# Routed attention rebuilt: stationary values, norms folded into the rotary table, gathers issued earlier

**Profiler page.** One profiled execution on the slowest core, in us unless ns is written; L12 is line 12 of the kernel. 1 busy time (PEld: TensorE's weight loads), 2 busy tenths in 40 slices (PEclk: granted clock), 3 DMA queues, 4 the chain that ended last, 5 costly groups with the idle time before them and its releaser, 6 DMA issues. The chain is left out here.

```text
span 1538.3 us, 37891 instructions
## 1 busy us (share of the span) xinstructions
PE 1415.8 (92%) x15238; PEld 1058.6 (69%) x15238; DVE 929.0 (60%) x3525; ACT 711.1 (46%) x1955; POOL 245.0 (16%) x274
## 2 busy tenths in 40 slices
PE   5889999999999999999998985988879989999996
PEld 4667888888888888888887862655734634645544
DVE  5889888665655565655656446767754445445422
ACT  3757778677777774555443541222211221312312
POOL 6785000000000000000000206000041060330202
PEclk9999999999999999999999997999979989999999
DMA  6433122200000000000000103000031040130101
GB/s 194 135 103 123 63 73 89 98 13 9 13 13 12 13 12 9 12 13 12 13 12 6 26 2 117 4 21 18 12 58 29 0 109 0 59 50 0 55 0 55
DMA packets 55749, 63.66 MB, mean 41 GB/s; under 512 B 13984, under 2 KB 49184, under 8 KB 55456
## 3 DMA queue, kind: packets, MB, share of 16 engines
q1 hardware_dynamic: 48160, 41.94, 8.6%
q0 software_dynamic: 7424, 19.41, 5.8%
HBM read 35.10 MB, written 26.23 MB: 40 GB/s over the span
## 5 line engine op out<-in xcount | busy, mean ns | idle before, releaser
L260 PE MATMUL ps_a<-xT,wqkv 128*128 128x128 f32 x2048 | 271.1, 284 | 21.7 <-DVE mx L472 13.4
L433 ACT ACTIVATE prob<-prob,nmx 128x192 f32<-128x192 f32 x512 | 226.5, 444 | 112.0 <-DVE nmx L476 111.8
L260 PEld LDWEIGHTS ps_a<-xT,wqkv 128*128 128x128 f32 x2048 | 246.8, 195 | 33.8 <-issue 20.7
L472 DVE CUSTOM_DVE_ANT_0 prob<-ps_sim,masks 128x192 f32<-128x192 f32 x512 | 151.8, 352 | 112.9 <-issue 112.4
L1666 PE MATMUL fps_g<-fxT,fw 128*128 128x512 f32 x384 | 172.9, 607 | 14.0 <-DVE fz L1808 9.1
L1733 ACT ACTIVATE fgates<-fps_g,fbias 128x512 f32<-128x512 f32 x96 | 62.3, 686 | 245.3 <-PE fps_g L1677 125.4
L1666 PEld LDWEIGHTS fps_g<-fxT,fw 128*128 128x128 f32 x384 | 74.2, 195 | 107.3 <-issue 102.4
L331 PE MATMUL ps_cd<-wo,oT 128*128 128x256 f32 x512 | 129.8, 397 | 10.0 <-issue 9.2
L1677 PE MATMUL fps_g<-fcT,fw 128*128 128x512 f32 x288 | 125.6, 592 | 0.0
L271 PE MATMUL ps_b<-wqkv,xT 128*64 128x256 f32 x1024 | 124.6, 385 | 0.0
L331 PEld LDWEIGHTS ps_cd<-wo,oT 128*128 128x128 f32 x512 | 93.4, 192 | 44.7 <-issue 33.3
(11 more groups left out here) (232 smaller groups left out, 2417.4 us busy)
## 6 DMA issues: line engine op xcount, KB each, us to landing
norm_rows<-h_wqo SPq DMA_DIRECT2D x16, 512.0 KB, 3.1
light_rows<-h_rows SPq DMA_DIRECT2D x16, 512.0 KB, 3.2
out<-fy SPq DMA_DIRECT2D x32, 256.0 KB, 2.1
stage<-light_rows SPq DMA_DIRECT2D x61, 128.0 KB, 2.1
fw<-in_ffn_w SPq DMA_DIRECT2D x1, 2048.0 KB, 9.0
wqkv<-in_wqkv SPq DMA_DIRECT2D x3, 512.0 KB, 4.6
h_wkv<-in_table,idc POOLq DMA_INDIRECT x64, 3.5
h_wkv<-in_heavy_kv_w SPq DMA_DIRECT2D x1, 1024.0 KB, 5.0
```

Of the source, the lines that this page charges most:

```text
L260: i = nc.tensor.matmul(ps[:, m * P:(m + 1) * P], wqkv[:, c, col + m * P:col + (m + 1) * P], xT[:, c, :], start=(c == 0), stop=(c == DC - 1))
L433: i = nc.scalar.activation(prob[:, u, :, h, :], prob[:, u, :, h, :], ACT.Exp, bias=nmx[:, u, h:h + 1], scale=SCALE, accum_out=den[:, at:at ...
L472: i = nc.vector.tensor_tensor_reduce(prob[:, u, :, h, :], seen(e, l), mask, 1.0, -3.4e38, ALU.add, ALU.max, mx[:, u, h:h + 1])
```

**Timings so far.**

| what | before |
|---|---|
| profiled execution, us | 1540.08 (span 1538.3) |
| PE, DVE, ACT, POOL busy over the span, us | 1415.8, 929.0, 711.1, 245.0 |
| `heavy` starts (its first instructions), us | 924.06 |
| first scores matmul of `heavy` starts, us | 948.1 |
| last output row of `heavy` scaled by DVE, us | 1124.31 |
| PE busy and granted clock, 1075 to 1100 us | 21.34 of 25 us, 1.00 |
| PE busy and granted clock, 1100 to 1125 us | 18.55 of 25 us, 0.67 |

**Reference program.**

```python
def _heavy_attn(xq, ctx, scores_kv, gamma, q_w, kv_w, null_kv, out_w, rope_q, rope_k):
    b = xq.shape[0]
    h, dh = (HEADS, DIM_HEAD)                       # 8 heads of 64
    xq = _rmsnorm(xq, gamma)                        # x / max(norm, 1e-12) * sqrt(256) * gamma
    ctx = _rmsnorm(ctx, gamma)
    q = (xq @ q_w).reshape(b, -1, h, dh).transpose(0, 2, 1, 3)
    kv = jnp.einsum('hdi,bni->bhnd', kv_w, ctx)
    k, v = (kv[..., :dh], kv[..., dh:])
    v = v * scores_kv[:, None, :, None]
    q = _apply_rope(rope_q[:, None], q)
    k = _apply_rope(rope_k[:, None], k)
    k = jnp.concatenate([nk, k], axis=2)            # one null key and value a head
    v = jnp.concatenate([nv, v], axis=2)
    sim = jnp.einsum('bhid,bhjd->bhij', q, k) * dh ** (-0.5)
    attn = jax.nn.softmax(sim, axis=-1)
    out = jnp.einsum('bhij,bhjd->bhid', attn, v)
    out = out.transpose(0, 2, 1, 3).reshape(b, -1, h * dh)
    return out @ out_w
```

**Modification.** The norms of the gathered rows are not applied to the rows: their inverse multiplies the rotary table and the gain of the values. All four batches are gathered at the end of `light`, and the sums of squares are taken there by ACT. In `heavy` the values are the stationary operand of their product, so the result comes out transposed; ACT divides the probabilities by their sum (which the exponential accumulates) before they are transposed, and copies the transposed ones out of PSUM. The null values enter in the output projection as one more product. POOL adds the two parts of the rotary turn. The first merges of `ffn` are spread over steps 24 to 33, and their gathers follow the turns on POOL.

```diff
+        h_late = sb("h_late", [P, 4096])
...
+        h_ss = sb("h_ss", [P, B, 2 * (KSEL // P)])
+        LATE = (B - 1) * 2 * (KSEL // P)
+        later_rows = h_late[:, 0:LATE * D].rearrange("p (b s d) -> p b s d", b=B - 1, d=D)
+        later_rope = h_late[:, LATE * D:LATE * (D + DH)].rearrange("p (b s d) -> p b s d", b=B - 1, d=DH)
+        h_rows = [h_rows0[:]] + [later_rows[:, b] for b in range(B - 1)]
+        h_rope = [h_rope0[:]] + [later_rope[:, b] for b in range(B - 1)]
+        h_rooted = top.enter_context(nc.semaphore("h_rooted"))
...
+            def squares(act, b):
+                act.wait_ge(got_rows[b], 16 * 2 * (KSEL // P))
+                if b >= 2:
+                    act.wait_ge(squared, b - 1)
+                for t in range(2 * (KSEL // P)):
+                    i = nc.scalar.activation(junk[:, b % 2 * EB + t, :], h_rows[b][:, t, :], ACT.Square, accum_out=h_ss[:, b, t:t + 1])
+                i.then_inc(squared, 1)
+            def routed(b):
+                e = Extra()
+                e.act_end = lambda act: squares(act, b)
+                return e
...
+                if g >= NT - (B - 1):
+                    return routed(g - (NT - (B - 1)))
...
-                    gather_routed(pool, 0, h_rows0, h_rope0)
+                    for b in range(B):
+                        gather_routed(pool, b, h_rows[b], h_rope[b])
...
+                    squares(act, B - 1)
+                    act.wait_ge(squared, B)
+                    nc.scalar.activation(h_ss[:], h_ss[:], ACT.Sqrt, scale=1.0 / D).then_inc(h_rooted, 1)
...
+            FRONT = ["x0", "x1", "q0", "q1", "k0", "k1", "v0", "tq0", "v1", "tq1", "tk0", "tk1"]
+            AHEAD = [["x0", "x1"], ["q0", "q1"], ["k0"], ["k1"], ["v0", "tq0"], ["v1", "tq1"], ["tk0"], ["tk1"]]
+            def side_names(step):
+                b, i = divmod(step, UB)
+                names = [(n, b + 1) for n in AHEAD[i]] if b + 1 < B else []
+                if step == 2:
+                    names.append(("null", 0))
+                if step == 26:
+                    names.append(("state", 0))
+                if step >= 7 and (step - 7) % HC == 0:
+                    names.append(("out", (step - 7) // HC))
+                return names
+            sides, nth = {-1: [(n, 0, m) for m, n in enumerate(FRONT)]}, {}
+            count = len(FRONT)
+            for step in range(LAST):
+                sides[step] = []
+                for n, b in side_names(step):
+                    sides[step].append((n, b, count))
+                    count += 1
+            for step in sides:
+                for n, b, m in sides[step]:
+                    nth[n, b] = m
...
+            def probs(u):
+                return prob[:, (u // HC) % 2, 2 * (u % HC):2 * (u % HC) + 2, :]
+            def after(engine, m):
+                engine.wait_ge(side_ev[m % 2], m // 2 + 1)
+            def produced(engine, m):
+                engine.wait_ge(side_done[m % 2], m // 2 + 1)
...
+            def pe_side(pe, name, b, m):
+                bank = ps_x[:, m % 2, :]
...
-                    pe.wait_ge(rows_ready, b + 1)
+                    pe.wait_ge(got_rows[b], 16 * 2 * S)
                     for t in range(2 * S):
-                        i = nc.tensor.transpose(ps_x[:, k, t * P:(t + 1) * P], rows[b][:, t, j * P:(j + 1) * P], ident[:])
+                        i = nc.tensor.transpose(bank[:, t * P:(t + 1) * P], rows[b][:, t, j * P:(j + 1) * P], ident[:])
...
+                else:
+                    after(pe, nth["null", 0])
+                    pe.wait_ge(oT_ev, b + 1)
+                    pe.wait_ge(pn_ev, b + 1)
+                    for c in range(HC):
+                        nc.tensor.matmul(bank[:, 0:D], oT[:, c, :], wo[:, c, :], start=(c == 0), stop=False)
+                    i = nc.tensor.matmul(bank[:, 0:D], pnT[:], nvw[:], start=False, stop=True)
+                i.then_inc(side_done[m % 2], 1)
...
+                if name[0] == "v":
+                    produced(act, m)
+                    act.wait_ge(scaled, 1)
+                    i = nc.scalar.activation(val[:, b % 2, j, :, :].rearrange("p h d -> p (h d)"), bank, ACT.Copy,
+                                             scale=vgain[:, b, j:j + 1])
...
+                    def turn(b):
+                        for t in range(2 * S):
+                            pool.wait_ge(turned_done, 2 * S * b + t + 1)
+                            nc.gpsimd.tensor_tensor(qk[:, t].rearrange("p h a d -> p (h a d)"),
+                                                    qk[:, t].rearrange("p h a d -> p (h a d)"),
+                                                    rot[:, t % 2].rearrange("p h a d -> p (h a d)"), ALU.add).then_inc(roped, 1)
+                    for b in range(B):
+                        turn(b)
+                    for b in range(EARLY):
+                        gather_early(b, 0, GT)
...
+                    for step in range(LAST):
+                        if 2 <= step <= UNITS + 1:
+                            u = step - 2
+                            act.wait_ge(pT_done, u + 1)
+                            nc.scalar.copy(probT[:, u % 2].rearrange("p j e q -> p (j e q)"), ps_p[:]).then_inc(pT_ev, 1)
+                        if step < UNITS:
+                            act.wait_ge(max_done, step + 1)
+                            for e in range(2):
+                                h = 2 * (step % HC) + e
+                                i = nc.scalar.activation(prob[:, (step // HC) % 2, h, :], ps_s[:, step % 2, e, 0:SEEN], ACT.Exp,
+                                                         bias=nmx[:, step % 2, e:e + 1], scale=SCALE,
+                                                         accum_out=den[:, (step // HC) % 2, h:h + 1])
+                            i.then_inc(exp_done, 1)
+                        if 1 <= step <= UNITS:
+                            u = step - 1
+                            act.wait_ge(rden_done, u + 1)
+                            for e in range(2):
+                                h = 2 * (u % HC) + e
+                                i = nc.scalar.activation(prob[:, (u // HC) % 2, h, :], prob[:, (u // HC) % 2, h, :], ACT.Copy,
+                                                         scale=rden[:, (u // HC) % 2, h:h + 1])
+                            i.then_inc(norm_done, 1)
+                        if step >= 6 and (step - 6) % HC == 0:
+                            g = (step - 6) // HC
+                            act.wait_ge(pn_done, g + 1)
+                            nc.scalar.copy(pnT[:], ps_s[0:H, step % 2, 0, 512 - P:512]).then_inc(pn_ev, 1)
+                        for n, b, m in sides[step]:
+                            act_side(act, n, b, m)
...
+                    for step in range(LAST):
+                        if step >= 6 and (step - 6) % HC == 0:
+                            g = (step - 6) // HC
+                            pe.wait_ge(norm_done, (g + 1) * HC)
+                            pe.wait_ge(exp_done, min(step - 1, UNITS))
+                            if g:
+                                pe.wait_ge(pn_ev, g)
+                            nc.tensor.transpose(ps_s[0:H, step % 2, 0, 512 - P:512], prob[:, g % 2, :, KSEL], ident[:]
+                                                ).then_inc(pn_done, 1)
...
+                                for n in ("tq0", "tq1", "tk0", "tk1"):
+                                    after(pe, nth[n, b])
+                            if step >= 2:
+                                pe.wait_ge(exp_done, step - 1)
+                            if step >= 8 and (step - 8) % HC == 0:
+                                pe.wait_ge(pn_ev, (step - 8) // HC + 1)
                             for e in range(2):
-                                i = nc.tensor.matmul(ps_s[:, step % 2, e, 0:KSEL + 1],
-                                                     qT[64 * e:64 * e + 64, b % 2, c, s * P:(s + 1) * P],
+                                i = nc.tensor.matmul(ps_s[:, step % 2, e, 0:SEEN], qT[64 * e:64 * e + 64, b % 2, c, s * P:(s + 1) * P],
...
+                        if 2 <= step <= UNITS + 1:
+                            u = step - 2
+                            pe.wait_ge(norm_done, u + 1)
                             if u:
                                 pe.wait_ge(pT_ev, u)
-                            if step >= 7 and (step - 7) % HC == 0:
-                                pe.wait_ge(oT_ev, (step - 7) // HC + 1)
                             for e in range(2):
                                 for j in range(S):
                                     i = nc.tensor.transpose(ps_p[:, (j * 2 + e) * P:(j * 2 + e + 1) * P],
-                                                            prob[:, u % 4, e, j * P:(j + 1) * P], ident[:])
+                                                            probs(u)[:, e, j * P:(j + 1) * P], ident[:])
...
+                        for n, b, m in sides[step][:1]:
+                            if n != "out":
```

(111 more changed lines are left out.)

265 lines of the change are left out of this document (85 added, 180 removed).

**Estimate beforehand.** The prediction saw the stage waiting on a ring of engines, with PE nearly full. Its terms, 14 + 10 - 2 + 5 - 3 = 24 us gained, gave 1508 us, range 1494 to 1523.

**Effect.** The kernel now needs 2.9% less time.

The kernel after takes 1489.2 us (median of four runs, 1488.94 to 1492.46), the kernel before on the same chip 1532.97 us (1529.36 to 1540.41): ratio 0.9713, 95% interval 0.9674 to 0.9752, 43.8 us less.

What follows compares the result with a forecast made beforehand.

Steps and rivals of the forecast that it cites:

- first maximum: Front of the routed-attention stage: without the gathered rows' norm and late gathers, the first score maximum comes about 14 us earlier.
- 24 steps: First 24 steps, also preparing the next batch: PE's projections fill the wait, 37.5 us a batch, 112 us, a gain of 10.
- last eight: Last eight steps of the stage: the ring through ACT binds, 30 us instead of 27.8, a loss of 2.
- drain: End of the stage: loses a transpose, a long DVE chain and the merges; about 10 us, a gain of 5.
- squares on ACT: Last tiles before the stage: the squares taken by ACT may cost 3 us.
- The ring over ACT: Each step: ACT's copy waits for transposes, these for the previous step's normalisation; no step shorter than 3.25 us.
- The rival: Whole stage: PE waits so often in the new ring that its clock falls, costing some 38 us, 1546 us; slower 0.05.

**Why the prediction was wrong.**

**The direction was right, the size was not.** The forecast was 1508 us (range 1494 to 1523), the measurement 1489.2. The forecast's sum was 24 us: first maximum 14 earlier, 24 steps 10 shorter, last eight 2 longer, drain 5 shorter, 3 for squares on ACT. Here a step works on one unit, a pair of heads for 128 queries, and four units make a group, whose output rows are scaled together; the 24 steps run from the first score maximum to the fifth group's output, the last eight from there to the seventh, the drain to the eighth. The traces give 10.4, 21.4, 4.6, 7.5 and 0, and 7.8 in the feed-forward net, which the sum did not hold: 42.5 us. Of the 18.5 us that the forecast fell short, 11.4 lie in the 24 steps and 7.8 in the net; the errors of the other terms cancel but for 0.7.

**The main cause is that PE no longer waits for DVE at the end of each group of four units.** In the kernel before, the transposed heads and their projection used the PSUM banks of the steps' own tiles, so PE stood still twice a group until DVE had emptied a bank: 15.1 us in the 24 steps, with a granted clock of 0.92 over the stretch. Behind one wait of 2.31 us, with a granted clock of 0.67 over the next 4.8 us, four transposes took 1.08 us in place of 0.66 and a projection 3.00 in place of 1.88. With nothing but those two results moved to other banks in the kernel before, the 24 steps fell from 122.3 to 99.6 us, and the whole kernel from 1534.4 to 1508.6 us; in the kernel after the 24 steps take 101.0. Of these 22.8 us, 15.2 are the idle time and 7.6 the same instructions at a clock of 0.97. The Trainium skill, "PSUM — Partial Sum Buffer", section "PSUM bank collisions raise a hardware error", says to guard PSUM with semaphores by bank (and quadrant) and not by address. By that rule PE could not write a product with the values (130 columns) while DVE reads the projection (256), even if the two stood side by side in their bank of 512; no run here tries that, and none shows a collision.

**The step that failed** is "In the first 24, PE's projections fill the wait: I estimate 37.5 us a batch, 112 us, a gain of 10". The 37.5 us stand without terms, and no term of the sum takes up what PE waits for in the kernel before, though the row of the transposed probabilities that was read for the forecast shows 7.2 us of waiting for DVE's copy of the heads over the whole stage. The measured batch is 33.7 us (101.0 over three). In place of the gain of 10 the runs showed that these waits and the clock behind them alone are worth 22.8 us. The waits that the forecast did name, 2.15 and 3.73 us ahead of the scaling of output rows, were DVE's own idle time, and it used them only to price the way to a slower kernel.

**The arithmetic that the change is built around was not where the time was.** The products with the values fell from 33.5 to 22.4 us in the stage, not to half. In the 24 steps they fell by 8.3 us (22.1 to 13.8) and the transposes of the heads (3.1 us) went, but the null values brought back 6.8 us of small products (3.5, 1.9 and 1.4). PE's busy time there fell by 10.3 us in all, while moving the banks alone, with the same instructions, took 7.6 off it by the clock. With each product with the values computed twice in the kernel after, the 24 steps grew by 6.6 us for 9.1 us more work on PE: there PE's work sets most of the pace, and a little slack (4.7 us, then 2.25) takes the rest. What the new arithmetic would give without the banks being freed was not tried.

**The front of the stage: the mechanism was right, the size was off, 10.4 in place of 14 us.** With the norms of batches 1 to 3 left out of the kernel before, the first maximum came 9.6 us earlier. In the kernel after POOL's first rotary addition started 5.1 us after its signal, a cost that the forecast did not have; with one small addition on POOL long before the stage the first maximum came another 9.0 us earlier (6.1 of them inside the stage, 2.9 ahead of it and unexplained) and the kernel took 1479.93 us. The squares on ACT, priced at 3 us, cost nothing that shows: from the rows being given to the stage's first instruction it is 54.7 us before and 54.75 after.

**The last eight steps and the drain.** The ring over ACT, in which ACT's copy waits for PE's transposes and these for ACT's normalisation, came out near the forecast: in five of the eight steps the exponentials start 3.05 to 3.38 us after those of the step before, against the 3.25 forecast. Eight times 3.25 is 26 us; what makes the forecast's 30 of it was not said. The stretch got 4.6 us longer, not 2. The 24 small products for the state of the net (3.66 us) were moved into it out of the drain; the step that holds them took 6.75 us and the next, with an output projection, 5.55. Behind them PE's granted clock was 0.50 from 1051 to 1056 us, though none of its waits just ahead was longer than 1.2 us. The products on PE, and the exponentials on ACT that follow each other around them (start, duration):

```profile
1047.69 3.66 PE L1357 MATMUL hps_x<-fbias,fw 128*128 128x1 f32 x24
...
1048.37 0.48 ACT L1434 ACTIVATE hprob<-hps_s,hnmx 128x257 f32<-128x257 f32 x1
...
1055.12 0.48 ACT L1434 ACTIVATE hprob<-hps_s,hnmx 128x257 f32<-128x257 f32 x1
```

The drain gained 7.5 us and not 5: these products (3.48 us there) had left it, and its granted clock rose from 0.61 to 1.00; no run separates the two. Without the waits but with the old arithmetic the last eight take 21.8 us at a clock of 1.00; against that, the ring through ACT, the moved products and the lower clock (0.84) cost 10.5 us. PE's waits in the kernel after in these eight steps, and then ACT's (us in total, times, longest):

```profile
PE hps_p L1491 <- ACT hprob L1443: 4.9, 4, 1.6
```

```profile
ACT hprobT L1429 <- PE hps_p L1491: 13.2, 8, 4.3
```

PE waits for the normalised probabilities, ACT for their transposes: each is the other's releaser.

**The feed-forward net, 7.8 us, was not in the sum.** In the kernel before, POOL's first addition after the routing's reduction over partitions falls into the net, starts 5.14 us late, and the products behind it take 13.28 us in place of 10.56. In the kernel after, the rotary additions meet that delay in the routed attention. With the small addition that opens the net taken out of the kernel after, the net still takes 406.2 us, so that addition isn't the reason. That the delay is what the net lost is read from the traces; the kernel before was not run with an early addition.

**The rival**, a clock that falls for the whole stage because PE waits in the new ring, did not come about in the 24 steps (granted clock 0.92 before, 1.00 after). The clock did fall in the last eight (0.94 to 0.84), lowest behind the moved products. The rival's price does not come out of its figures: 26 waits of 2.15 to 3.73 us are 56 to 97 us, not 38.

**What to carry to other kernels.**

Before pricing new arithmetic in a pipelined stage, list what the busiest engine waits for in that stage, by releaser: two results that share a PSUM bank with the steps' tiles cost 22.8 us here, and moving them to other banks gave it back with no arithmetic changed. Count a wait of PE at more than its length, since half as much again was lost to the clock here (15.1 us of idling, 7.6 of slower instructions). When an engine is given its first instruction of a kind, look whether that one starts when it is released, and if not, let an early one that nobody waits for take the delay.

**What was not expected of the hardware.**

POOL's first ordinary addition after a reduction over partitions started late each time: by 5.14 us in the net of the kernel before and by 5.1 us in the routed attention of the kernel after, and by 4.1 to 5.5 us in all six runs that have no early addition. Copies and issues of DMA in between did not take the delay away, an addition did: put right behind the reduction, it started 7.14 us after the reduction's record, part of which may be the reduction itself, and the next addition was not late. The Trainium skill, "GPSIMD Engine Reference", section "2.1 Instruction dispatch", says that the first call to a freshly loaded routine of POOL pays a load of instruction memory of about 6 us that no instruction in the profile shows. The six delays are somewhat shorter than that figure; that they are such a load fits, but the traces show only the delay and what takes it away.

A pause of PE is not always followed by the lower clock. Behind waits of 2.3 to 2.4 us in the routed attention of the kernel before, instructions ran slower (3.00 us in place of 1.88, granted clock 0.67), while in the last tiles of `light` the same output projections took 2.60 and 3.60 us in the kernel after and 1.97 and 1.96 us in the run that added one early addition on POOL to it, behind pauses of much the same length (2.75 and 2.36 us against 2.82 and 2.65). And the lower clock came without such a pause too: behind the 24 products of one column each it was granted at 0.50 in the kernel after. What made the difference stays open.
